# An eight-tile graph-attention pipeline: gathers in threes behind a later sum, and the work ahead of tile 0 in another order

## The chip, the cores and the metric
One Trainium2 chip, eight cores. Each core computes 256 of the 2048 output rows with no exchange between cores. The metric is the device time of the slowest core in microseconds (us).

## The reference
Two graph-attention layers, each with a residual and a layer norm; everything is float32.

```python
def gat0(x, adj):                     # 16 heads of 32
    seq = (x @ W_seq).reshape(N, 16, 32)
    s = leaky_relu(score1[:, :, None] + score2[:, None, :], 0.2) + (1 - adj) * -65500
    hidden = einsum('hij,jhd->ihd', softmax(s), seq).reshape(N, 512)
    return elu(hidden @ W_out + b_out)
def gat1(x, adj):                     # 8 heads of 64, softmax over adj > 0, then elu and a
    ...                               # four-layer perceptron 512-256-128-256-512
x = layernorm(x + gat0(x, adj))
x = layernorm(x + gat1(x, adj))
```

The adjacency matrix (2048 x 2048) has about one entry in 500 set, made symmetric, plus the diagonal: some five neighbours for a row.

## The kernel before
The kernel uses the sparsity. Of layer 0 a core computes only the rows that its own 256 rows reach, at most 1024, in RT = 8 row tiles of 128. For each row tile there are up to 768 edges, six chunks (EC = 6) of 128, one edge per partition.

**Ahead of tile 0.** TensorE projects all 16 node tiles (line 2407, `project`) and ScalarE copies each to `stage`, from which SyncE writes it to the table `rows0` in device memory. Meanwhile GpSimd gathers the adjacency rows of the eight row tiles, VectorE scans them for neighbours (`scan`, line 2073) and counts them, TensorE turns counts into start places (`starts`, line 2452), ScalarE makes two sign rows per tile (`find_bounds`, line 1859), VectorE compares them into a mask, `owner` (`own_between`, line 2102), TensorE uses the mask to give each edge its row's neighbour list (`pick`, line 2470), ScalarE copies that (`copy_picked`) and VectorE makes the neighbours' indices for two tiles at a time (`pick_edges`, lines 2108 to 2117). Which step stands behind which projection is written out by hand in STARTS_BEHIND, PICKS_BEHIND, BOUNDS_BEHIND and DEGREES_BEHIND: the key is the projected tile, the value the row tiles. `sum_degrees` (line 1850, ScalarE, 1.9 us each) counts the row sums for an overflow flag. `factors` makes the row terms of the scores from the gathered `a_reach`; `row_factors` (TensorE, line 2483) spreads them to the edges of a tile, and `add_factors` (VectorE, line 2146) adds up their three bfloat16 parts. Two pairs of PSUM banks take turns in `factors_ps`.

**The loop.** For tile t, GpSimd gathers 768 rows of 528 float32 from `rows0` (`gather_edges`, line 1775: six indirect DMAs, one per chunk, into one of GATHERS = 3 buffers). VectorE makes the scores (`edge_scores`, lines 2159 to 2161), ScalarE their exponentials (`exps`), VectorE weighs the six chunks (`weigh`, line 2168), and TensorE sums the edges into rows (`sum_edges`, lines 2498 and 2501, two matmuls per chunk; semaphore `sum_ready` counts one per tile). VectorE divides (`normalise`, lines 2183 to 2187), TensorE turns the result (`turn_hidden`, line 2507) and multiplies by W_out (`output_rows`, line 2568), VectorE adds the residual and normalises (`residual`, `norm`), and TensorE makes the second layer's rows (`second_rows`, lines 2553 and 2555).

Every engine runs its own instruction stream in a fixed order and waits on semaphores. In iteration t of the loop VectorE does normalise(t-1), residual(t-2), join(t+1), weigh(t+1), norm(t-2), scores1(t-3), edge_scores(t+2). TensorE does turn_hidden(t-1), sum_edges(t), second_rows(t-3), turn_x1(t-2), output_rows(t-1). GpSimd's stream is: adjacency rows, `a_reach` (line 1789), a maximum over partitions, four rows of x (line 1755), gather_edges(0) to (7) with four more x gathers behind tile 4's, then small gathers of places (line 1804), and at the end the second layer's gather of 12 (line 1816, rows of 520 float32), whose score step on VectorE is line 2343 and waits for three gathers at a time. Tile 0's first three chunks have a semaphore of their own (`first_in`, OWN_GROUP = 3) and are scored, raised and weighed apart from the other three.

Of the kernel before, what the change touches and what calls it, by code (L numbers as in the profile page):

```python
# [1329 lines left out]
SPOT_GROUP = 4  # L1330

PLACES_BEHIND, LIST_BEHIND, WA0_BEHIND = 2, 3, 4
STARTS_BEHIND = {6: (0,), 7: (1,), 8: (2,), 9: (3,), 10: (4,), 11: (5,), 12: (6,), 13: (7,)}
PICKS_BEHIND = {10: (0,), 11: (1,), 12: (2,), 13: (3,), 14: (4,), 15: (5, 6, 7)}
BOUNDS_BEHIND = {8: (0,), 9: (1,), 10: (2,), 11: (3,), 13: (4,), 14: (5, 6), 15: (7,)}
# [71 lines left out]
def sparse_path(nc, arrays, tables, flag, out, memory, sems):  # L1407
# [135 lines left out]
    def factors_ps(t):  # L1543

        pair = psum[:, 6 - 2 * (t % 2):8 - 2 * (t % 2), :].rearrange("p b n -> p (b n)")
        return pair[:, FACTORS_AT:FACTORS_AT + EC * FACTORS]
# [119 lines left out]
    with nc.Block() as block:  # L1666
# [74 lines left out]
        def _(pool):  # L1741
# [16 lines left out]
            def gather_edges(t):  # L1758
# [8 lines left out]
                if t == 1:  # L1767
                    pool.wait_ge(factors_added, RT)
                if t == 2:
                    pool.wait_ge(weighted, EC)  # L1770
                if t >= GATHERS:
                    pool.wait_ge(sum_ready, t - GATHERS + 1)
                rows = edge_rows(t % GATHERS, ROW0)
                for c in range(EC):
                    nc.gpsimd.indirect_dma_start(rows[:, c, :], None, tables["rows0"],  # L1775
                                                 Offset(neighbour[:, t, c:c + 1], 0))\
                        .then_inc(first_in if t == 0 and c < OWN_GROUP else edges_in[t % GATHERS], 16)
# [5 lines left out]
            for k in range(ADJ_BUFS, RT):  # L1783
                gather_rows(k)
            pool.wait_ge(a_out, 16)
            for k in range(RT):
                if k == RT // 2:
                    pool.wait_ge(scanned, RT - 1)
                nc.gpsimd.indirect_dma_start(a_reach[:, k, :], None, tables["a_of0"],
                                             Offset(node_u[:, k:k + 1], 0)).then_inc(a_reach_in, 16)  # L1790
            pool.wait_ge(bmax_part_made, 1)
            nc.gpsimd.partition_all_reduce(bmax[:, :], bmax_part[:, :], P, RMAX).then_inc(bmax_made, 1)
            gather_x(0)
# [26 lines left out]
        def _(act):  # L1820
# [58 lines left out]
            for t in range(T):  # L1879
# [10 lines left out]
                if t == TURN_SCORES_AT:  # L1890
# [3 lines left out]
                        .then_inc(scores_copied, 1)  # L1894
                for q in BOUNDS_BEHIND.get(t, ()):
                    find_bounds(q)
                for q in PICKS_BEHIND.get(t, ()):
                    copy_picked(q)
                for q in DEGREES_BEHIND.get(t, ()):
                    sum_degrees(q)  # L1900
            list_own()
            sum_degrees(2)
            sum_degrees(3)
            copy_waT(1)
            copy_wa(1)
            sum_degrees(4)
            sum_degrees(5)
            exps(0, first_score, first_exp, slice(0, OWN_GROUP))
            exps(0, chunks=slice(OWN_GROUP, EC))
            sum_degrees(6)  # L1910
# [78 lines left out]
        def _(dve):  # L1989
# [280 lines left out]
            for q in range(RT + 3):  # L2270
                if q < RT:
                    scan(q)
                if 2 <= q < RT + 2:
# [5 lines left out]
                if q % 2 == 0 and q >= 6:  # L2279
                    pick_edges(q - 6)  # L2280
            factors()
            join(0)
            join(1)
            pick_edges(RT - 2)
            for t in range(RT):
                add_factors(t)
            edge_scores(0, first_score, slice(0, OWN_GROUP))
            weigh(0, first_exp, range(OWN_GROUP))
            edge_scores(0, chunks=slice(OWN_GROUP, EC))
            weigh(0, chunks=range(OWN_GROUP, EC))  # L2290
            own_edges(RT)
# [3 lines left out]
            edge_scores(1)  # L2295
            normalise(0)
# [82 lines left out]
        def _(pe):  # L2379
# [94 lines left out]
            def row_factors(t):  # L2474
# [3 lines left out]
                if t == 1:  # L2478
                    pe.wait_ge(picked_copied, RT)
# [7 lines left out]
            def sum_edges(t):  # L2487
# [4 lines left out]
                if t == 0:  # L2492
                    pe.wait_ge(factors_added, RT)
                    pe.wait_ge(picked_copied, RT)
# [35 lines left out]
            for t in range(RT):  # L2530
                row_factors(t)
            add_and_turn_wa(1)
            own_starts()

# [43 lines left out]
            for t in range(RT + 4):  # L2578
# [4 lines left out]
                if t == 0:  # L2583
                    pick(RT)
# [138 lines left out]
```

## Time and profile before

| what | us |
|---|---|
| median of 3 runs | 318.78 (314.02 to 318.94) |
| the profiled execution | 318.24 |
| its span, core 3, the slowest | 316.5 |
| spans of the other seven cores | 305.3 to 310.3 |
| TensorE matmul busy on core 3 | 235.3 (74% of the span) |
| VectorE busy | 180.6 (57%) |
| ScalarE busy | 102.9 (33%) |
| GpSimd busy | 96.5 (30%) |

A timeline row gives the start, the duration, the engine (PE is TensorE, DVE VectorE, ACT ScalarE, POOL GpSimd), the source line, the operation with output and input tiles, and a count where equal instructions are merged into one row. An indirect DMA's row on GpSimd is the time in which it is issued, not the transfer.

### The profile page before, as it was taken

Reading aid. Unit: us, or ns where it says so; the run is one execution under the profiler, and the core shown is the slowest. Engines: PE = TensorE matmul, PEld = TensorE weight load, DVE = VectorE, ACT = ScalarE, POOL = GpSimd, SP = SyncE. Lnnn points to the kernel's source line nnn. Section 1 sums busy time; section 2 is a strip of 40 time slices with the busy share of each in tenths; the row PEclk is TensorE's granted clock in tenths of the full one; section 3 lists DMA queues with packets and bytes.
Section 4 is the critical chain, followed back from the end, with each engine's and each line's share of the span. In section 5 each row is a group of like instructions: output and inputs, shape, how many; then the busy total and the mean of one; then the engine's idle time right before and its main releaser. Section 6 shows DMA issues by size and latency. Waiting matters only on the chain.

```text
span 316.5 us, 3244 instructions; the slowest of 8 cores (305.3 to 316.5 us)
## 1 busy us (share of the span) xinstructions
PE 235.3 (74%) x1060; PEld 149.4 (47%) x1060; DVE 180.6 (57%) x543; ACT 102.9 (33%) x172; POOL 96.5 (30%) x103
## 2 busy tenths in 40 slices
PE   0667899998576475694996598989899683296860
PEld 0322644344233164572764375848586373174830
DVE  3167579789823975687725647657443523366341
ACT  1011024465307716622206051525336622001240
POOL 0000251103730725774774207542200002750000
PEclk9999699999969555987799599999999988589796
DMA  7999299989981527675786506224000004670001
GB/s 213 287 314 364 83 345 316 329 272 198 247 265 67 121 84 186 161 214 132 177 240 125 168 0 168 74 86 148 34 0 35 36 34 106 186 214 1 0 0 71
DMA packets 23114, 48.25 MB, mean 152 GB/s; under 512 B 7347, under 2 KB 10419, under 8 KB 21686
## 3 DMA queue, kind: packets, MB, share of 16 engines
q0 software_dynamic: 7232, 26.87, 31.1%
q1 hardware_dynamic: 15718, 21.14, 20.9%
q8 instruction: 9, 0.15, 0.2%
q14 instruction: 11, 0.09, 0.1%
q10 hardware_dynamic: 144, 0.01, 0.0%
HBM read 40.36 MB, written 7.12 MB: 150 GB/s over the span
## 4 chain that ended last, share of the span: by engine, by line
PE 42%; DVE 24%; issue 11%; DMA 7%; POOL 6%; ACT 6%; SPq 1%; POOLq 0%; ACTq 0%; DVEq 0%
PE s_psum L2407 10%; PE s_psum L2568 7%; DMA s_consts<-consts 5%; DVE s_feat L2168 4%; PE s_psum L2553 4%; PE s_psum L2555 4%; PE s_psum L2501 4%; PE s_psum L2498 4%; DVE s_found L2073 3%; POOL s_feat L1775 3%; POOL s_feat L1816 3%; PE s_psum L2507 2%; DVE s_adj_buf L2058 2%; PE s_psum L2625 2%; DMA s_feat<-rows,s_own_spot 1%
## 5 line engine op out<-in xcount | busy, mean ns | idle before, releaser
L2407 PE MATMUL s_psum<-s_w_seq,s_feat 128*128 128x512 f32 x128 | 65.3, 660 | 13.1 <-DMA s_feat<-xT 10.5
L1775 POOL DMA_INDIRECT s_feat<-rows,s_neighbour x48 | 48.4, 1008 | 53.5 <-PE s_psum L2501 13.3
L2407 PEld LDWEIGHTS s_psum<-s_w_seq,s_feat 128*128 128x128 f32 x128 | 25.8, 212 | 42.1 <-issue 27.4
L2498 PE MATMUL s_psum<-s_feat,s_joins 128*128 128x256 f32 x96 | 31.9, 417 | 4.1 <-DVE s_feat L2168 4.1
L2168 DVE TENSOR_TENSOR s_feat<-s_feat 128x512 f32<-128x512 f32 x48 | 29.7, 685 | 5.1 <-ACT s_feat L1873 4.5
L2501 PE MATMUL s_psum<-s_feat,s_joins 128*128 128x272 f32 x96 | 32.3, 421 | 0.0
L2568 PE MATMUL s_psum<-s_w_out,s_places 128*128 128x512 f32 x64 | 30.1, 613 | 0.0
L2198 DVE SCALAR_TENSOR_TENSOR s_eb<-s_eb,s_positive 128x512 f32<-128x512 f32 x8 | 5.5, 691 | 39.0 <-ACT s_eb L1948 34.1
L2498 PEld LDWEIGHTS s_psum<-s_feat,s_joins 128*128 128x128 f32 x96 | 19.6, 212 | 8.2 <-issue 4.1
L1748 POOL DMA_INDIRECT s_adj_buf<-adj,s_node_u x8 | 8.0, 994 | 50.2 <-DVE s_node_u L2067 36.5
L2553 PE MATMUL s_psum<-s_w_second,s_x1T 128*128 128x256 f32 x64 | 20.3, 400 | 3.7 <-ACT s_x1T L1923 3.3
L1835 ACT ACTIVATE s_stage<-s_psum 128x512 f32<-128x512 f32 x16 | 9.4, 596 | 40.5 <-PE s_psum L2407 40.5
L2073 DVE FIND_INDEX8 s_found<-s_consts,s_adj_buf 128x8 uint32<-128x520 f32 x32 | 21.6, 696 | 0.0
L2501 PEld LDWEIGHTS s_psum<-s_feat,s_joins 128*128 128x128 f32 x96 | 20.0, 209 | 3.3
L2555 PE MATMUL s_psum<-s_w_second,s_x1T 128*128 128x272 f32 x64 | 20.9, 407 | 0.0
L2568 PEld LDWEIGHTS s_psum<-s_w_out,s_places 128*128 128x128 f32 x64 | 12.2, 199 | 12.5 <-issue 12.3
L1804 POOL DMA_INDIRECT s_own_spot<-spots,s_spot_row x12 | 11.7, 977 | 14.8 <-PE s_psum L2501 12.1
L2553 PEld LDWEIGHTS s_psum<-s_w_second,s_x1T 128*128 128x128 f32 x64 | 12.4, 200 | 7.1 <-ACT s_x1T L1923 3.8
L1947 ACT ACTIVATE s_positive<-s_psum 128x512 f32<-128x512 f32 x8 | 4.8, 597 | 32.2 <-PE s_psum L2569 23.2
L1850 ACT ACTIVATE s_adj_buf<-s_adj_buf 128x2048 f32<-128x2048 f32 x8 | 15.2, 1902 | 0.0
L2611 PE MATMUL s_psum<-s_feat,s_joins 128*128 128x256 f32 x24 | 8.9, 456 | 7.8 <-DVE s_feat L2349 7.2
L2555 PEld LDWEIGHTS s_psum<-s_w_second,s_x1T 128*128 128x128 f32 x64 | 12.8, 199 | 1.9
(197 smaller groups left out, 357.6 us busy)
## 6 DMA issues: line engine op xcount, KB each, us to landing
rows<-s_stage SPq DMA_DIRECT2D x16, 256.0 KB, 5.0
s_feat<-xT SPq DMA_DIRECT2D x3, 1024.0 KB, 16.6
rows<-s_stage SPq DMA_DIRECT2D x8, 260.0 KB, 2.7
s_adj_buf<-adjT SPq DMA_DIRECT2D x2, 1024.0 KB, 15.0
s_w_seq<-w_seq SPq DMA_DIRECT2D x1, 1024.0 KB, 6.7
s_x_reach<-w_seqT SPq DMA_DIRECT2D x1, 1024.0 KB, 15.1
s_x_reach<-w_headsT SPq DMA_DIRECT2D x1, 1024.0 KB
s_w_out<-w_out SPq DMA_DIRECT2D x1, 1024.0 KB
```

Of the source, the lines that this page charges most:

```text
L1775: nc.gpsimd.indirect_dma_start(rows[:, c, :], None, tables["rows0"], Offset(neighbour[:, t, c:c + 1], 0))\
L1804: nc.gpsimd.indirect_dma_start(own_spot[:, o, c:c + 1], None, tables["spots"], Offset(spot_row[:, 0, o, c:c + 1], 0)).then_inc(own_spots_i ...
L1816: nc.gpsimd.indirect_dma_start(edge_rows(o, ROW1)[:, c, :], None, tables["rows1"], Offset(own_spot[:, o, c:c + 1], 0)).then_inc(own_edges_ ...
L1850: nc.scalar.activation(shares, shares, ACT.Sign, accum_out=degree[:, q:q + 1]).then_inc(degree_made, 1)
L2073: last = nc.vector.max_index(found[:, i * PICKS:(i + 1) * PICKS], const("ones")[:, 0:PICKS], adj_share(q, i))
L2168: nc.vector.tensor_tensor(v, v, rows[:, c, D:ROW0].unsqueeze(2).broadcast_to([P, L0.H, L0.DH]), ALU.mult)\
L2407: last = nc.tensor.matmul(psum[:, t % 2, :], xT_all[:, t, k, :], w_seq[:, k, :], start=(k == 0), stop=(k == KT - 1))
L2498: nc.tensor.matmul(psum[:, 4 + 2 * (t % 2), 0:HALF], joins[:, t % 2, c, :], rows[:, c, 0:HALF], start=(c == 0), stop=(c == EC - 1))
L2501: last = nc.tensor.matmul(psum[:, 5 + 2 * (t % 2), 0:ROW0 - HALF], joins[:, t % 2, c, :], rows[:, c, HALF:ROW0], start=(c == 0), stop=(c = ...
L2553: nc.tensor.matmul(psum[:, 2, 0:HALF], x1T[:, k, :], w_second[:, k, 0:HALF], start=(k == 0), stop=(k == KT - 1))
L2555: last = nc.tensor.matmul(psum[:, 3, 0:HALF + 2 * L1.H], x1T[:, k, :], w_second[:, k, HALF:], start=(k == 0), stop=(k == KT - 1))
L2568: nc.tensor.matmul(psum[:, 1, :], hT[:, k, :], w_out[:, k, :], start=(k == 0), stop=False)
```

## The change
Four things are done.

1. `gather_edges` waits for other things. Tile 1's gather waits until three chunks of tile 0 are weighed (before: until all eight tiles' factors were added). From tile 2 on a gather waits for sum_ready at t - GATHERS + 2 (before: tile 2 for the six weighed chunks of tile 0, and from tile 3 on sum_ready at t - GATHERS + 1). After the third DMA of each tile GpSimd waits until those three have landed.
2. The first four gathers of x go ahead of `a_reach`'s eight, and these wait, after the third and the sixth, until all issued so far have landed (before: one wait for scan 6 after the fourth).
3. The hand-written order behind the projections changes for starts, picks and bounds of the later tiles.
4. Fewer factors come ahead of tile 0. On VectorE two are added before the first scores, two behind them, 4 and 5 behind tile 0, 6 and 7 behind tile 1's scores; `pick_edges` of tiles 4 to 7 comes behind tile 0. On TensorE row_factors(0), pick(7), row_factors(1) are followed by the second layer's vectors, and row_factors(6) and (7) stand behind sum_edges(0). Their PSUM banks are 6 and 7 and 0 and 1 by turns (before 6, 7 and 4, 5). ScalarE's row sums spread out behind tile 0's exponentials.

```diff
+PACED = 3
-STARTS_BEHIND = {6: (0,), 7: (1,), 8: (2,), 9: (3,), 10: (4,), 11: (5,), 12: (6,), 13: (7,)}
-PICKS_BEHIND = {10: (0,), 11: (1,), 12: (2,), 13: (3,), 14: (4,), 15: (5, 6, 7)}
-BOUNDS_BEHIND = {8: (0,), 9: (1,), 10: (2,), 11: (3,), 13: (4,), 14: (5, 6), 15: (7,)}
+STARTS_BEHIND = {6: (0,), 7: (1,), 8: (2,), 9: (3,), 10: (4,), 11: (5,), 13: (6,), 14: (7,)}
+EARLY_FACTORS = 6
+PICKS_BEHIND = {10: (0,), 11: (1,), 12: (2,), 13: (3,), 14: (4, 5), 15: (6,)}
+BOUNDS_BEHIND = {8: (0,), 9: (1,), 10: (2,), 11: (3,), 12: (4,), 13: (5, 6), 14: (7,)}
...
     def factors_ps(t):
-        pair = psum[:, 6 - 2 * (t % 2):8 - 2 * (t % 2), :].rearrange("p b n -> p (b n)")
+        first = (6, 0)[t % 2]
+        pair = psum[:, first:first + 2, :].rearrange("p b n -> p (b n)")
...
                 pool.wait_ge(edges_made, t // 2 + 1)
                 if t == 1:
-                    pool.wait_ge(factors_added, RT)
-                if t == 2:
-                    pool.wait_ge(weighted, EC)
-                if t >= GATHERS:
-                    pool.wait_ge(sum_ready, t - GATHERS + 1)
+                    pool.wait_ge(weighted, OWN_GROUP)
+                if t >= 2:
+                    pool.wait_ge(sum_ready, t - GATHERS + 2)
                 rows = edge_rows(t % GATHERS, ROW0)
                 for c in range(EC):
+                    if c == OWN_GROUP and t == 0:
+                        pool.wait_ge(first_in, 16 * OWN_GROUP)
+                    elif c == OWN_GROUP:
+                        pool.wait_ge(edges_in[t % GATHERS],
+                                     16 * (EC * (t // GATHERS) + (OWN_GROUP if t % GATHERS else 0)))
                     nc.gpsimd.indirect_dma_start(rows[:, c, :], None, tables["rows0"],
...
+            gather_x(0)
             pool.wait_ge(a_out, 16)
             for k in range(RT):
-                if k == RT // 2:
-                    pool.wait_ge(scanned, RT - 1)
+                if k and k % PACED == 0:
+                    pool.wait_ge(a_reach_in, 16 * k)
                 nc.gpsimd.indirect_dma_start(a_reach[:, k, :], None, tables["a_of0"],
...
-            gather_x(0)
             for t in range(RT):
                 gather_edges(t)
...
@@ ScalarE, behind the projections
             list_own()
+            copy_waT(1)
+            copy_picked(RT - 1)
+            copy_wa(1)
             sum_degrees(2)
+            exps(0, first_score, first_exp, slice(0, OWN_GROUP))
             sum_degrees(3)
-            copy_waT(1)
-            copy_wa(1)
-            sum_degrees(4)
-            sum_degrees(5)
-            exps(0, first_score, first_exp, slice(0, OWN_GROUP))
             exps(0, chunks=slice(OWN_GROUP, EC))
-            sum_degrees(6)
+            for q in range(4, RT - 1):
+                sum_degrees(q)
...
@@ VectorE
-                if q % 2 == 0 and q >= 6:
+                if q in (6, 8):
                     pick_edges(q - 6)
             factors()
+            own_between(RT - 1)
             join(0)
+            add_factors(0)
+            add_factors(1)
+            edge_scores(0, first_score, slice(0, OWN_GROUP))
+            add_factors(2)
+            add_factors(3)
+            weigh(0, first_exp, range(OWN_GROUP))
             join(1)
-            pick_edges(RT - 2)
-            for t in range(RT):
-                add_factors(t)
-            edge_scores(0, first_score, slice(0, OWN_GROUP))
-            weigh(0, first_exp, range(OWN_GROUP))
             edge_scores(0, chunks=slice(OWN_GROUP, EC))
             weigh(0, chunks=range(OWN_GROUP, EC))
+            for t in range(4, EARLY_FACTORS):
+                add_factors(t)
+            pick_edges(RT - 4)
+            pick_edges(RT - 2)
             own_edges(RT)
             own_edges(RT + 1)
             own_between(RT)
             own_between(RT + 1)
             edge_scores(1)
+            for t in range(EARLY_FACTORS, RT):
+                add_factors(t)
             normalise(0)
...
@@ TensorE
-            for t in range(RT):
-                row_factors(t)
+            row_factors(0)
+            pick(RT - 1)
+            row_factors(1)
             add_and_turn_wa(1)
             own_starts()
+            for t in range(2, EARLY_FACTORS):
+                row_factors(t)
...
                 if t == 0:
+                    for n in range(EARLY_FACTORS, RT):
+                        row_factors(n)
                     pick(RT)
                     pick(RT + 1)
```

## Rows read from the trace of the kernel before

**Rows 1.** Spans and mean granted clock by core (of full speed); the slowest core.
```profile
core 3: 316.5 us, clock 0.872
```

**Rows 2.** The page's part 4, the chain that ended last, shares by engine.
```profile
PE 42%; DVE 24%; issue 11%; DMA 7%; POOL 6%; ACT 6%; SPq 1%; POOLq 0%; ACTq 0%; DVEq 0%
```

**Rows 3.** TensorE's timeline, 139 to 219 us: start us, us, engine, line, operation.
```profile
139.93 0.62 PE L2501 MATMUL s_psum<-s_feat,s_joins 128*128 128x272 f32 x2
...
188.80 0.62 PE L2501 MATMUL s_psum<-s_feat,s_joins 128*128 128x272 f32 x2
...
203.54 0.62 PE L2501 MATMUL s_psum<-s_feat,s_joins 128*128 128x272 f32 x2
...
212.96 0.66 PE L2507 MATMUL s_psum<-s_consts,s_stage 128*128 128x128 f32 x4
...
218.33 0.62 PE L2501 MATMUL s_psum<-s_feat,s_joins 128*128 128x272 f32 x2
```

**Rows 4.** One iteration: busy PE, PEld, DVE, ACT, POOL; clock, DMA, GB/s.
```profile
204.20:219.00 14.80, 13.90 (x58) 9.83 (x57) 9.51 (x24) 5.82 (x9) 3.86 (x4) 1.00 0.40 123
```

**Rows 5.** GpSimd, 76 to 198 us; in brackets idle time before and its end.
```profile
76.10 0.95 POOL L1789 DMA_INDIRECT s_a_reach<-a_of,s_node_u  x1 [17.02 <-DMA a_of<-s_ab]
...
103.85 0.94 POOL L1775 DMA_INDIRECT s_feat<-rows,s_neighbour  x1 [12.96 <-DMA rows<-s_stage]
...
117.48 0.94 POOL L1775 DMA_INDIRECT s_feat<-rows,s_neighbour  x1 [5.88 <-DVE s_edge_factors L2146]
...
190.18 1.34 POOL L1775 DMA_INDIRECT s_feat<-rows,s_neighbour  x1 [13.27 <-PE s_psum L2501]
...
196.68 0.95 POOL L1775 DMA_INDIRECT s_feat<-rows,s_neighbour  x1 [0.27 <-issue]
```

**Rows 6.** VectorE's timeline inside the loop, 193 to 196 us.
```profile
193.84 0.25 DVE L2159 TENSOR_TENSOR s_score<-s_feat,s_edge_factors 128x96 f32<-128x96 f32 x1
...
195.14 0.69 DVE L2187 TENSOR_TENSOR s_stage<-s_psum,s_rec 128x512 f32<-128x512 f32 x1
```

**Rows 7.** Timeline of GpSimd and VectorE, the second layer's gather, 266 to 279 us.
```profile
266.95 0.96 POOL L1816 DMA_INDIRECT s_feat<-rows,s_own_spot  x1 [0.91 <-DMA rows<-s_stage]
...
273.04 0.94 POOL L1816 DMA_INDIRECT s_feat<-rows,s_own_spot  x1 [0.27 <-issue]
273.30 0.18 DVE L2343 TENSOR_TENSOR s_score<-s_feat,s_psum 128x24 f32<-128x24 f32 x1 [5.68 <-DMA s_feat<-rows,s_own_spot]
...
278.36 0.18 DVE L2343 TENSOR_TENSOR s_score<-s_feat,s_psum 128x24 f32<-128x24 f32 x1 [2.27 <-DMA s_feat<-rows,s_own_spot]
```

**Rows 8.** Core 7's DMA issues, the 4-byte gather: count, us to landing.
```profile
s_own_spot<-spots,s_spot_row POOLq DMA_INDIRECT x12, 2.9
```

**Rows 9.** TensorE's timeline, turn and sum of tile 2 after an idle time.
```profile
148.50 1.12 PE L2507 MATMUL s_psum<-s_consts,s_stage 128*128 128x128 f32 x4 [4.20 <-DVE s_stage L2187]
149.41 1.06 PE L2498 MATMUL s_psum<-s_feat,s_joins 128*128 128x256 f32 x2
...
156.34 0.62 PE L2501 MATMUL s_psum<-s_feat,s_joins 128*128 128x272 f32 x2
```

**Rows 10.** Timeline of TensorE and VectorE around scan 7, 89 to 97 us.
```profile
89.31 0.59 PE L2452 MATMUL s_psum<-s_count,s_consts 128*128 128x1 f32 x2 [5.52 <-DVE s_count L2086]
...
89.76 6.53 PE L2407 MATMUL s_psum<-s_w_seq,s_feat 128*128 128x512 f32 x8
...
90.85 0.55 DVE L2102 TENSOR_TENSOR s_owner<-s_bounds 128x768 bf16<-128x768 bf16 x1
```

**Rows 11.** VectorE's timeline between the factor reductions and tile 0's normalisation.
```profile
110.77 5.95 DVE L2146 TENSOR_REDUCE s_edge_factors<-s_psum 128x192 f32<-128x576 f32 x8
...
126.41 0.15 DVE L2095 CAST s_carried<-s_psum 128x1 f16<-128x1 f32 x1
...
130.30 0.56 DVE L2102 TENSOR_TENSOR s_owner<-s_bounds 128x768 bf16<-128x768 bf16 x1 [1.10 <-ACT s_bounds L1859]
...
132.08 0.69 DVE L2187 TENSOR_TENSOR s_stage<-s_psum,s_rec 128x512 f32<-128x512 f32 x1
```

More of the change, by code:

```diff
@@ L1894, in _ @@
                         .then_inc(scores_copied, 1)
+                for q in PICKS_BEHIND.get(t, ()):
+                    copy_picked(q)
                 for q in BOUNDS_BEHIND.get(t, ()):
                     find_bounds(q)
-                for q in PICKS_BEHIND.get(t, ()):
-                    copy_picked(q)
                 for q in DEGREES_BEHIND.get(t, ()):
@@ L2269, in _ @@
             split_bias()
-            for q in range(RT + 3):
+            for q in range(RT + 2):
                 if q < RT:
                     scan(q)
-                if 2 <= q < RT + 2:
+                if q >= 2:
                     own_edges(q - 2)
@@ L2478, in row_factors @@
                 if t == 1:
-                    pe.wait_ge(picked_copied, RT)
+                    pe.wait_ge(v_copied, T)
                 if t >= 2:
@@ L2492, in sum_edges @@
                 if t == 0:
+                    pe.wait_ge(picked_copied, RT)
+                if t == 1:
                     pe.wait_ge(factors_added, RT)
-                    pe.wait_ge(picked_copied, RT)
                 pe.wait_ge(joins_made, t + 1)
```

## The prediction
> **What bounds the kernel now.** I read the spans of the eight cores first, then the chain that ended last, then the timelines of each engine ahead of tile 0 and inside the loop over the eight row tiles. Core 3 ends last [rows 1]. The profiled execution took 318.24 us against its span of 316.5, so 1.7 us lie around the span; the median of the runs shown, 318.78, is 0.5 above that execution. The chain names TensorE most [rows 2]. The reader is to see three things in the timelines.
>
> First, TensorE's pitch. Call sum(t) the twelve matmul pairs of lines 2498 and 2501 for tile t. Sum(5) ends at 204.16 and sum(6) at 218.95 [rows 3]: 14.8 us per tile, of which TensorE works 13.9 at the full clock [rows 4]. From the end of sum(1), 140.55, to that of sum(6) it is 78.4 us, and from there to the end of the span 97.5.
>
> Second, the gather of a tile runs beside that. It is six indirect DMAs, some 1.22 us apart; those of tile 7 start at 190.18, 0.8 us after sum(4) ends at 189.42, and the last is issued by 197.63 [rows 3, 5].
>
> Third, VectorE's fixed order. In iteration t of the loop at line 2297 edge_scores(t+2) is the last call, and normalise(t) is the first of the next iteration; from the start of the one to the end of the other it is 2.0 us, 193.84 to 195.83 [rows 6]. TensorE, once its other work of an iteration is done, comes to turn_hidden(t), which needs normalise(t), and sum(t+1) stands behind it. So whatever edge_scores(t+2) waits for, sum(t+1) waits for.
>
> **The change, part by part: the loop.** The line that decides is the wait of gather_edges on sum_ready: t - GATHERS + 1 from t = 3 on becomes t - GATHERS + 2 from t = 2 on. One sum counts per tile, so the gather of tile t+2 waits for sum(t), where it waited for sum(t-1), the one that frees its buffer. It starts one tile later. A further wait splits it: three issues, then until those three have landed, then three more. Queued behind these waits on GpSimd are only later gathers and, after tile 4's, the second four of x, which nobody needs sooner; but edge_scores(t+2) needs all six.
>
> What three gathers cost until a reader can start is shown by the last gather of the kernel, in a quiet stretch: first issue at 266.95, VectorE's wait for the third ends at 273.30 [rows 7], 6.35 us. Two threes are 12.7, and 0.3 for GpSimd's gap before its next issue [rows 5] makes 13.0. Low bound: a gather of only 4-byte elements needs 2.9 us to land [rows 8]; behind two issues of 1.22 that is 5.3 per three. High bound: with earlier ones in flight the sixth lands 5.3 after its issue, 273.04 to 278.36 [rows 7], which gives 7.7. I stay with the row of like size.
>
> The new cycle, from the end of sum(t) to the end of sum(t+1), is then: 0.8 to the first issue; 13.0 for the two threes; 2.0 for edge_scores(t+2) and normalise(t); 0.1 to TensorE; then the turn and the sum. With no idle time before them these took 6.0, 212.96 to 218.95 [rows 3]. TensorE's other work in an iteration is 13.9 less 6.0, about 8 us, so of the 15.9 before the turn it idles about 8. After an idle time of 4.2 turn and sum took 8.5, 148.50 to 156.96 [rows 9]; the first pairs took 1.06 in place of 0.59, so the clock had fallen to its lower level, 1.2 GHz. I take 8.5. Sum: 0.8 + 13.0 + 2.0 + 0.1 + 8.5 = 24.4 us.
>
> VectorE's weigh(t+1), residual and norm have their inputs before the wait and fit into the idle stretch: cost 0 while it lasts; without it they are the 9.5 us of VectorE work per tile in [rows 4], still under 14.8. The delay acts on sum(2) to sum(6), five cycles; sum(7) needs no further gather, and the tail keeps its 97.5. Five cycles are 122.0 in place of 78.4: **+43.6 us**.
>
> The Trainium skill's "DMA: Bandwidth & Descriptors", section "Anatomy of one DMA — SWDGE (gpsimd) path", prices such a DMA at about 2.0 us plus its bytes over 436 GB/s. An estimate by that page: one of 270,336 bytes lands after 2.6 us, three after 5.1, and the cycle would be 21.9. The trace does not agree: its three took 6.35 in a quiet stretch, and the measurement decides.
>
> **The part ahead of tile 0.** TensorE waits 5.52 us for the count of scan 7 before project(14) [rows 10]. With starts(7) moved behind project(14) that project can start 5.5 us earlier. But project(15) now stands behind pick(4), pick(5) and starts(7). Pick(4) waits for the mask that VectorE makes after scan 7, at 90.85 [rows 10], and pick(5) for two signs and one more mask, some 2.5 us on. That puts project(15) near 94 against 96.3, and as TensorE was idle just before, it should take nearer the 6.5 us that project(14) took [rows 10]. So the last projected rows leave as before: 0, between a gain of 2.5 (full clock) and a loss of 2.
>
> The first four x gathers, 4.6 us of GpSimd, move ahead of a_reach. They were hidden in GpSimd's wait of 12.96 us before 103.85 and stay hidden in its wait of 17.02 before 76.10 [rows 5]. The waits put into a_reach hold about 2 us each (3 to land, less an issue) and are over by about 93, before factors() asks. Cost 0; without that cover, 4.
>
> Gather 0 then starts at 103.85 as before, and its first three are there at 110.3. Six of the eight factor reductions, 5.95 us in all from 110.77 [rows 11], no longer stand ahead of the first scores. Scores 0.7, exponential 0.4, two reductions 1.5 and three weighings 1.9 give three weighted chunks at about 114.8, so gather 1 starts 2.7 before its old 117.48 [rows 5]. The second three are there at 117.0; weighing ends at 120.2 and sum(0) at about 121, some 9 earlier.
>
> That does not reach sum(1). VectorE goes on in order: factors 4 and 5 1.5, two pick_edges 3.5, then from own_edges to the last owner mask 4.45 (126.41 to 130.86 [rows 11], paced by ScalarE's signs), ending at 129.7. Gather 1 has landed by 127.8. Then edge_scores(1) 0.8, factors 6 and 7 1.5, normalise(0) 1.2: 133.2, and the old one ended at 132.77 [rows 11]. **+0.4 us**; between -3 and +4 by the bounds above. Tile 2's gather, free after gather 1, lands near 138.5, about when VectorE comes to it: 0.
>
> **Total.** 316.5 + 43.6 + 0.4 + 1.7 = 362.2; I say 362.
>
> **Rivals.**
> A. The threes land faster, or the clock recovers sooner. At 5.3 per three the cycle is 2.1 shorter: 352. With turn and sum at 6.0: 350. For it: the tiny gathers; the old sums show the low clock only in their first half. Against it: the reader of [rows 7] waited longer. (The skill's page named above leans this way: 350.)
> B. A longer cycle. Turn and sum wholly at the lower level, twice 6.0, are +3.5 per cycle: 380. Threes at 7.7 are +2.7: 376. For it: TensorE idles longer than in any row shown. Against it: it was back at full speed within one sum [rows 9].
> C. The loop keeps its pitch of 14.8, because the later gather lands beneath TensorE's other work; sum(0)'s 9 us may then be won: 309 to 318. It decides from this point: from the sum's end to the landing at most 8.8 - 2.1 = 6.7 us. Six bare issues take 7.45, 190.18 to 197.63, without a landing [rows 5]. The rows speak against it.
> D. The new waits are met when reached and do nothing: 318. But a three is issued in 3.4 us and lands after 6.35, and sum(t) runs long after gather t+1 has been issued, whose last is out 7.5 after sum(t-1) [rows 5] while sum(t) ends 14.8 after it.
>
> **How the numbers follow.** Main case (a cycle of 23.3 to 25.6: 356 to 368) 0.55; A 0.17; B 0.21; C 0.04; D 0.03. The range, 346 to 380, runs from A with a front gain of 3 to B's cold end. About 2% is what a measurement of this kernel can tell from no change. C gives the 0.03 of faster and a part of same, D the rest of same, 0.04 together; all others are slower by 8% and more, 0.93.
>
> **What would show it.** In the changed profile: GpSimd idle about 3 us after each third gather, put down to a landing; the first gather of tiles 3 to 7 within 1 us after a sum; edge_scores of tiles 3 to 7 waiting; TensorE idle some 8 us before each turn_hidden and its granted clock at the lower level after it; sum ends about 24 us apart; sum(1) ending near 141. It would be wrong with a cycle under 20 us, with an edge_scores that doesn't wait, or with sum(1) ending before 137 or after 145.

## The result, and the profile after

The changed kernel took 374.75 us (median of 4 runs, 372.01 to 376.87) against 318.27 for the kernel before it (314.02 to 318.94): a ratio of 1.1858, 95% interval 1.1681 to 1.2036. It is slower, and 12.7 us slower than the 362 predicted: inside the range of 346 to 380, but outside the main case's 356 to 368. In some executions of the kernels below, the cores of one half of the chip run some per cent longer at a lower granted clock; the times given are those of the other executions.

The profiled execution took 376.87 us against its span of 375.1. First the spans of the cores, then the chain that ended last, then three rows of the waits of the slowest core (us in total, times, longest).

```profile
core 2: 375.1 us, clock 0.819
core 3: 372.0 us, clock 0.823
core 4: 366.8 us, clock 0.838
...
core 7: 361.7 us, clock 0.845
```

```profile
PE 37%; issue 20%; DVE 16%; DMA 13%; POOL 6%; ACT 3%; SPq 2%; POOLq 0%; DVEq 0%; ACTq 0%
```

```profile
PE s_psum L2522 <- DVE s_stage L2193: 72.7, 6, 15.9
POOL s_feat L1781 <- PE s_psum L2516: 66.7, 5, 16.6
...
POOL s_feat L1781 <- DMA s_feat<-rows,s_neighbour: 30.9, 8, 4.3
```

Against [rows 2] the chain has DMA at 13% where it had 7. The three waits are the change: TensorE waits ahead of turn_hidden (L2522) for normalise (L2193), 72.7 us in six times; GpSimd waits five times for a sum (L2516), and eight times, once per tile, for its own third gather.

One cycle on core 4, one of the six cores whose threes came near the predicted time, as the timelines of GpSimd, VectorE and TensorE show it (start us, us, engine, line, operation; idle time before and its end):

```profile
170.41 0.94 POOL L1781 DMA_INDIRECT s_feat<-rows,s_neighbour  x1 [14.21 <-PE s_psum L2516]
...
176.99 0.94 POOL L1781 DMA_INDIRECT s_feat<-rows,s_neighbour  x1 [3.14 <-DMA s_feat<-rows,s_neighbour]
...
194.76 0.94 POOL L1781 DMA_INDIRECT s_feat<-rows,s_neighbour  x1 [9.29 <-PE s_psum L2516]
```

```profile
184.11 0.26 DVE L2165 TENSOR_TENSOR s_score<-s_feat,s_edge_factors 128x96 f32<-128x96 f32 x1 [15.16 <-DMA s_feat<-rows,s_neighbour]
...
185.42 0.69 DVE L2193 TENSOR_TENSOR s_stage<-s_psum,s_rec 128x512 f32<-128x512 f32 x1
```

```profile
169.03 0.62 PE L2516 MATMUL s_psum<-s_feat,s_joins 128*128 128x272 f32 x2
...
186.16 1.12 PE L2522 MATMUL s_psum<-s_consts,s_stage 128*128 128x128 f32 x4 [12.32 <-issue]
187.07 1.06 PE L2513 MATMUL s_psum<-s_feat,s_joins 128*128 128x256 f32 x2
...
193.37 0.62 PE L2516 MATMUL s_psum<-s_feat,s_joins 128*128 128x272 f32 x2
```

Read it as the prediction's sum. The sum before ends at 169.65 and the first gather starts 0.76 later (predicted 0.8). The first three take 6.58 to the start of the fourth gather, the second three 7.12 to the start of the scores: 13.7 (13.0). Scores and normalise end at 186.11, 2.0 on (2.0); turn and sum take 7.83, from 186.16 to 193.99, their first pairs at 1.06 where full speed is 0.59 (8.5). In all 24.3 (24.4). Where [rows 3] had 14.8 per tile, the four cores 4 to 7 start their gathers 23.9 to 24.4 apart from tile 3's to tile 7's.

The slowest core is another matter. The windows between the sum ends of core 2, sum(1) to sum(6) (us, busy PE, PEld, DVE, ACT, POOL; clock, DMA share, GB/s):

```profile
140.98:167.57 26.59, 12.38 (x39) 8.39 (x39) 13.14 (x26) 3.44 (x7) 5.67 (x6) 0.68 0.26 61
167.57:195.61 28.04, 12.12 (x43) 8.38 (x41) 9.30 (x20) 5.33 (x8) 9.45 (x10) 0.70 0.40 96
195.61:223.00 27.39, 15.60 (x58) 11.38 (x58) 9.55 (x22) 5.82 (x9) 5.67 (x6) 0.75 0.33 69
223.00:249.60 26.60, 16.45 (x59) 11.93 (x59) 9.55 (x22) 5.82 (x9) 5.66 (x6) 0.74 0.28 72
249.60:280.50 30.90, 16.03 (x58) 11.62 (x57) 10.25 (x30) 5.82 (x9) 13.22 (x14) 0.72 0.45 112
```

Five cycles are 139.5 us here where 122.0 were predicted: +17.5. The tail from 280.50 to the span's end is 94.6 (97.5): -2.9. Sum(1) ends at 140.98 (about 141), and 1.8 lie around the span (1.7). Together 14.6 to 14.7, which is 376.87 less 362.2. The whole miss of the profiled run lies in the length of a cycle on this core. Turn and sum have no part in it: for sum(2) to sum(6) they took 8.6, 7.9, 7.9, 8.7 and 8.4, of 8.5 predicted. It is the threes: those of tiles 3 to 7 took 84.0 us together, where five times 13.0 is 65. Tile 4's:

```profile
168.33 0.94 POOL L1781 DMA_INDIRECT s_feat<-rows,s_neighbour  x1 [16.23 <-PE s_psum L2516]
...
175.66 0.94 POOL L1781 DMA_INDIRECT s_feat<-rows,s_neighbour  x1 [3.89 <-DMA s_feat<-rows,s_neighbour]
```

```profile
185.63 0.26 DVE L2165 TENSOR_TENSOR s_score<-s_feat,s_edge_factors 128x96 f32<-128x96 f32 x1 [19.13 <-DMA s_feat<-rows,s_neighbour]
```

7.33 and 9.97 for the same two threes that took core 4 6.58 and 7.12. Core 3 does the same, and in this execution only these two. It is not always they that end last: of the four executions, cores 2 and 3 were the slowest in two (375.1 and 373.0 us for the slower of them), and core 4 in the other two (370.2 and 372.9), of which there is no trace.

### The profile page after: what moved, and what is told of

Read it like the earlier page. It is cut to its first block, busy times and chain, and to the rows that moved or that the text cites. A ratio compares the mean times of both kernels' runs of the same rounds, so it can differ in the third digit from the quotient of the medians.

```text
span 375.1 us, 3243 instructions; the slowest of 8 cores (361.7 to 375.1 us)
## 1 busy us (share of the span) xinstructions
PE 234.6 (63%) x1060; PEld 152.1 (41%) x1060; DVE 180.6 (48%) x543; ACT 103.1 (27%) x172; POOL 93.8 (25%) x103
## 3 DMA queue, kind: packets, MB, share of 16 engines
HBM read 40.36 MB, written 7.12 MB: 127 GB/s over the span
## 4 chain that ended last, share of the span: by engine, by line
PE 37%; issue 20%; DVE 16%; DMA 13%; POOL 6%; ACT 3%; SPq 2%; POOLq 0%; DVEq 0%; ACTq 0%
PE s_psum L2421 7%; PE s_psum L2513 6%; PE s_psum L2516 6%; DMA s_feat<-rows,s_neighbour 6%; POOL s_feat L1781 4%; DMA s_consts<-consts 4%; DVE s_found L2079 3%; PE s_psum L2586 3%; PE s_psum L2522 3%; PE s_psum L2573 2%; PE s_psum L2571 2%; POOL s_feat L1822 2%; DVE s_adj_buf L2064 2%; SPq L1687 2%; PE s_psum L2645 1%
## 5 line engine op out<-in xcount | busy, mean ns | idle before, releaser
L1781 POOL DMA_INDIRECT s_feat<-rows,s_neighbour x48 | 46.2, 963 | 109.0 <-PE s_psum L2516 66.7
L2421 PE MATMUL s_psum<-s_w_seq,s_feat 128*128 128x512 f32 x128 | 63.2, 642 | 13.2 <-DMA s_feat<-xT 12.2
L2522 PE MATMUL s_psum<-s_consts,s_stage 128*128 128x128 f32 x32 | 8.0, 398 | 72.7 <-DVE s_stage L2193 72.7
L2165 DVE TENSOR_TENSOR s_score<-s_feat,s_edge_factors 128x96 f32<-128x96 f32 (+1 forms) x9 | 2.2, 247 | 77.4 <-issue 52.3
L2513 PE MATMUL s_psum<-s_feat,s_joins 128*128 128x256 f32 x96 | 36.1, 464 | 1.6 <-DVE s_feat L2174 1.6
L2516 PE MATMUL s_psum<-s_feat,s_joins 128*128 128x272 f32 x96 | 35.5, 457 | 0.0
L2522 PEld LDWEIGHTS s_psum<-s_consts,s_stage 128*128 128x128 f32 x32 | 5.1, 198 | 74.7 <-DVE s_stage L2193 74.3
L2513 PEld LDWEIGHTS s_psum<-s_feat,s_joins 128*128 128x128 f32 x96 | 22.1, 241 | 7.0 <-DVE s_feat L2174 2.1
L2516 PEld LDWEIGHTS s_psum<-s_feat,s_joins 128*128 128x128 f32 x96 | 22.5, 235 | 4.4
L1929 ACT ACTIVATE s_places<-s_psum 128x512 f32<-128x512 f32 x8 | 4.8, 596 | 62.6 <-PE s_psum L2522 62.6
L1841 ACT ACTIVATE s_stage<-s_psum 128x512 f32<-128x512 f32 x16 | 9.4, 594 | 34.6 <-PE s_psum L2421 34.6
L1945 ACT ACTIVATE s_stage<-s_psum 128x512 f32<-128x512 f32 x8 | 4.8, 595 | 43.4 <-PE s_psum L2573 43.4
L1856 ACT ACTIVATE s_adj_buf<-s_adj_buf 128x2048 f32<-128x2048 f32 x8 | 15.2, 1899 | 0.0
## 6 DMA issues: line engine op xcount, KB each, us to landing
s_feat<-xT SPq DMA_DIRECT2D x3, 1024.0 KB, 17.5
```

The costliest lines, as they stand in the source:

```text
L1841: nc.scalar.activation(stage[:, t % STAGES, 0:D], psum[:, t % 2, :], ACT.Copy).then_inc(v_copied, 1)
L1856: nc.scalar.activation(shares, shares, ACT.Sign, accum_out=degree[:, q:q + 1]).then_inc(degree_made, 1)
L2421: last = nc.tensor.matmul(psum[:, t % 2, :], xT_all[:, t, k, :], w_seq[:, k, :], start=(k == 0), stop=(k == KT - 1))
L2513: nc.tensor.matmul(psum[:, 4 + 2 * (t % 2), 0:HALF], joins[:, t % 2, c, :], rows[:, c, 0:HALF], start=(c == 0), stop=(c == EC - 1))
L2516: last = nc.tensor.matmul(psum[:, 5 + 2 * (t % 2), 0:ROW0 - HALF], joins[:, t % 2, c, :], rows[:, c, HALF:ROW0], start=(c == 0), stop=(c = ...
L2522: last = nc.tensor.transpose(psum[:, bank, k * P:(k + 1) * P], src[:, k * P:(k + 1) * P], const("ident"))
```

## The experiments

Two parts of the change work in the loop: the later wait on the sum ("late") and the pause after the third gather ("threes"). The first four runs take them apart.

**before_late.** The kernel before, with the one wait and nothing else.

```diff
-                if t == 2:
-                    pool.wait_ge(weighted, EC)
-                if t >= GATHERS:
-                    pool.wait_ge(sum_ready, t - GATHERS + 1)
+                if t >= 2:
+                    pool.wait_ge(sum_ready, t - GATHERS + 2)
```

> The kernel before with one wait changed: each gather from tile 2 on waits for the sum one tile later; nothing else. Theory 'late start' makes it as slow as the same wait in the changed kernel without pauses: 355 to 366 us, with TensorE idle about 6 us before each turn. Rival 'it takes the new order too': under 335.

Measured 355.36 and 357.01 us: some 38 of the 56 us come from this one wait.

**late_only.** The changed kernel without the pause.

```diff
-                    if c == OWN_GROUP and t == 0:
-                        pool.wait_ge(first_in, 16 * OWN_GROUP)
-                    elif c == OWN_GROUP:
-                        pool.wait_ge(edges_in[t % GATHERS], ...)
```

> The changed kernel without the pause after the third DMA; each gather still waits for the sum one tile later. Theory 'late start': from the sum's end 0.8, six issues 7.3 and a landing some 4 after the last begins, about 11 to 12 in place of the 14.5 measured, then 2.1 and 8.5: cycles of 22 us in place of 24.3, 10 to 13 us less than the changed kernel: 360 to 366. Rival 'the pauses cost it': near the kernel before, 318 to 330.

Measured 356.31 (355.28 to 357.28), under the 360 to 366 expected. Beside before_late that leaves no difference for the re-ordered front, and the pause costs 18.4 in the presence of the late start. The first four cycles are 20.5 to 24.4 us, where two threes gave 24 and more, and the fifth, that of tile 7, is 24 to 28, where it was 27 to 31.

**threes_only.** The changed kernel with the old starts (the first edit reversed), the pause kept.

> The changed kernel with the old start of each gather (tile 2 behind tile 0's six weighed chunks, tile t behind sum(t-3)); the pause after the third DMA stays, and so does the new order ahead of tile 0. Theory 'late start': the landing, 0.8 + 13 to 14 us after the sum that starts the gather, comes before the next sum ends 14.8 us on, so edge_scores waits a few us that TensorE's other work hides: 317 to 324 us. Rival 'the pauses cost it': each holds GpSimd about 3 us, eight tiles, and with the slower landings most of the loss stays: 345 or more.

Measured 326.95 to 328.77, above the 317 to 324 expected. Two things are in it. On cores 4 to 7 ScalarE stood still once or twice in the loop, for 5 to 11 us, which the timeline of core 7 puts down to nothing that the core did:

```profile
220.34 0.60 ACT L1947 ACTIVATE s_stage<-s_psum 128x512 f32<-128x512 f32 x1 [10.26 <-remote]
```

Cores 1 to 3 have no such stop and still span 313.5 to 317.8 us, against 303.7, 300.9 and 303.9 for the same cores of front_only, below, from which this kernel differs by the pause alone. VectorE's timeline on core 1 shows where it goes, at the scores of tile 3:

```profile
151.39 0.26 DVE L2167 TENSOR_TENSOR s_score<-s_feat,s_edge_factors 128x96 f32<-128x96 f32 x1 [6.95 <-issue]
```

The gathers follow each other closely here, so the pauses add up: tile 3's starts at 135.41 where front_only's starts at 129.26, and its six are there 16.0 us later. The scores wait for them ahead of normalise(1), and sum(2) ends at 161.2 against 151.7; the lag stays at that from there on. So the pause costs about 10 us on this core even with the old starts, by the same wait in VectorE's order, and 13 to 17 on cores 2 and 3, whose scores of tile 5 waited as well (4.4 and 6.3 us). With the late start behind it, it is 18.4. The expectation had put all of these waits beneath TensorE's other work.

**front_only.** Both taken back: only the re-ordered part ahead of tile 0.

> The changed kernel with both taken back: old starts of the gathers, no pause after the third DMA; left are the new order ahead of tile 0 and the a_reach and x gathers. Theory: sum(0) ends 7 to 9 us earlier than before but sum(1) does not, as VectorE's fixed order holds normalise(0): 316 to 320 us. Rival 'the earlier sum(0) carries through': 308 to 312. Rival 'the front itself costs': 325 or more.

Measured 316.82 (316.22 to 317.89), no different from the kernel before. In the traced execution it is cores 4 to 7 that set this time: they span 311.6 to 314.8 us, cores 0 to 3 300.9 to 303.9. On cores 4 to 7 ScalarE stood still within the first tiles, as the timeline of core 5 shows:

```profile
143.75 0.41 ACT L1871 ACTIVATE s_picked_sb<-s_psum 128x108 f32<-128x108 f32 x2 [13.59 <-remote]
```

On cores 0 to 3, without such a stop, the front leaves a few us: in the kernel before, the seven cores other than the slowest span 305.3 to 310.3. It had won some 10 to 13 at sum(0) on these four; core 2's timeline of TensorE, in which sum(0) ends near 118, shows where the rest goes:

```profile
124.76 0.49 PE L2481 MATMUL s_psum<-s_carried,s_owner 128*128 128x18 f16 x12 [6.36 <-DVE s_owner L2105]
...
128.00 1.11 PE L2519 MATMUL s_psum<-s_consts,s_stage 128*128 128x128 f32 x4 [2.75 <-DVE s_stage L2190]
```

TensorE is early and idles 9.1 us before sum(1), for the owner masks and normalise of VectorE.

The next question: the late start costs so much because edge_scores(t+2) stands ahead of normalise(t) in VectorE's order (the third reading of the prediction). If that is so, moving it behind takes most of the loss away though the gathers start as late as ever.

**late_behind.** The changed kernel, both waits in it, with edge_scores just ahead of the weighing that uses it.

```diff
                 if 0 <= t - 1 < RT:
                     join(t + 1)
...
+                if 3 <= t + 1 < RT:
+                    edge_scores(t + 1)
                 if t + 1 < RT:
                     weigh(t + 1)
...
-                if 1 <= t and t + 2 < RT:
-                    edge_scores(t + 2)
```

> The changed kernel, gathers as late and in threes as there; only VectorE's loop order differs: edge_scores(t+1) stands behind residual(t-2) and join, just ahead of weigh(t+1), so normalise(t) no longer stands behind a wait for a gather. Theory 'the loss comes through VectorE's order': TensorE gets its turn at once, the landing 14.6 us after a sum is followed by scores and weighing (5 us) for the sum after next; norm comes at about 20, some 2 after TensorE asks: a cycle of about 16.7 in place of 24 to 27: 328 to 342 us. Rival 'the gathers themselves bound the loop (GpSimd and the transfers)': above 360.

Measured 337.12 to 338.57 us in place of 374.75: 36 us come back. The timeline of VectorE on core 4 shows the new order, in which scores no longer wait in front of normalise (L2193):

```profile
176.18 0.69 DVE L2204 SCALAR_TENSOR_TENSOR s_eb<-s_eb,s_positive 128x512 f32<-128x512 f32 x1 [8.81 <-ACT s_eb L1954]
...
179.53 0.25 DVE L2165 TENSOR_TENSOR s_score<-s_feat,s_edge_factors 128x96 f32<-128x96 f32 x1
...
185.74 0.69 DVE L2193 TENSOR_TENSOR s_stage<-s_psum,s_rec 128x512 f32<-128x512 f32 x1
193.86 0.69 DVE L2204 SCALAR_TENSOR_TENSOR s_eb<-s_eb,s_positive 128x512 f32<-128x512 f32 x1 [7.43 <-ACT s_eb L1954]
```

One cycle is 17.7 us, 176.18 to 193.86. The scores of tiles 4 to 6 start with no idle time, so there the landing no longer ends last (those of tile 3 still waited 5 to 9 us for it, those of tile 7 1.5 to 4); normalise follows soon behind the weighing. VectorE waits 7 to 9 us at the residual instead, for the exponential of ScalarE (L1954).

**threes_behind** and **front_behind.** The same move in threes_only and in front_only, to see whether the new order is good without the late start.

> The changed kernel with the old starts of the gathers, still in threes, and edge_scores moved behind residual as in late_behind. Theory: the only cost that threes had with old starts (327) was edge_scores waiting ahead of normalise; now no gather is waited for, cycle 14.8: 310 to 318 us. Rival 'threes cost by what they do to the transfers': stays at 325 or more.

> As threes_behind, but without the pause after the third DMA. Theory: in front_only (316.8) edge_scores waited for gathers of tiles 2 to 4 only, some 2 to 4 us in all, so 311 to 317 us. Rival 'pacing keeps ScalarE from its pauses, so threes_behind is the faster of the two by 4 us or more'.

Both expectations missed. Threes_behind took 325.96 to 326.37, about what threes_only took; front_behind took 327.44 and 327.91, slower than front_only's 316.82. The rival in front_behind's expectation, that pacing makes threes_behind the faster by 4 us or more, is not borne out: they are 1.6 apart. The move is no improvement in itself: it helps only where the scores' input is late. TensorE's timeline on core 2 of front_behind shows its price:

```profile
166.91 0.66 PE L2519 MATMUL s_psum<-s_consts,s_x_reach 128*128 128x128 f32 x4 [2.08 <-DVE s_x_reach L2213]
182.88 0.79 PE L2519 MATMUL s_psum<-s_consts,s_x_reach 128*128 128x128 f32 x4 [2.08 <-DVE s_x_reach L2213]
200.61 0.66 PE L2519 MATMUL s_psum<-s_consts,s_x_reach 128*128 128x128 f32 x4 [2.14 <-DVE s_x_reach L2213]
```

A tile takes 16.0, then 17.7 us where it took 14.8 [rows 3], though all gathers are early: the scores now stand ahead of the end of norm, which TensorE's turn of x1 needs, and it idles 2.1 us for it. I had priced the moved 0.8 us of VectorE at nothing. This run has stops of ScalarE too (13.4 us on core 7), as front_only has, so of its 11 us over front_only only the pitch is explained.

**net_later.** On core 4 tile 7's second three took 11.54 us in the changed kernel where tiles 3 to 6 took 6.45 to 7.12. The DMA issues of that core between 240 and 264 us (KB each) hold the perceptron's weights, which SyncE issues behind the third tile of the second layer's table, 1.5 MB with the biases (the expectation below says 2.4). The two largest:

```profile
s_w_seq<-w1T SPq DMA_DIRECT2D x1, 512.0 KB
s_w_seq<-w4T SPq DMA_DIRECT2D x1, 512.0 KB
```

```diff
-NET_BEHIND = 2
+NET_BEHIND = 5
```

> The changed kernel with the perceptron's weights loaded behind the second layer's rows of tile 5, not 2. Theory: in the changed kernel tile 7's second three gathers took 9.7 to 12.3 us on all eight cores against 6.5 to 7.1 for tiles 3 to 6 of most, because these 2.4 MB now move at the same time; without them 3 to 5 us less: 369 to 372. Rival 'tile 7's gather is slow for another reason (spots, last tile)': no change, 374 to 376.

Measured 366.24 to 369.87. On all eight cores tile 7's second three is back to 6.6 to 7.2 us, from 9.7 to 12.3. On core 2 it runs from GpSimd's fourth gather to VectorE's scores:

```profile
249.03 0.94 POOL L1781 DMA_INDIRECT s_feat<-rows,s_neighbour  x1 [4.03 <-DMA s_feat<-rows,s_neighbour]
```

```profile
255.66 0.26 DVE L2165 TENSOR_TENSOR s_score<-s_feat,s_edge_factors 128x96 f32<-128x96 f32 x1 [10.34 <-issue]
```

The collision is real and worth about 5 us: the fifth cycle is 5 to 7 us shorter on six cores, and 1 to 2 on cores 0 and 6.

**pairs.** How much of a three is a fixed landing, and how much the bytes? The changed kernel with a pause after the second and after the fourth gather.

```diff
-                    elif c == OWN_GROUP:
+                    elif c in (2, 4):
```

> The changed kernel, but GpSimd waits for a landing after the second and after the fourth gather of a tile in place of after the third: three twos instead of two threes, the same bytes. Theory 1: what a wait costs is a fixed landing behind the last issue. A three takes 6.4 to 7.5 us in the changed kernel, of which two issues of 1.22 are 2.4; a two then takes 5.2 to 6.3, three of them 15.6 to 18.9 in place of 12.8 to 15.0, and a cycle is 2.8 to 3.9 us longer: over five cycles +14 to +20, 388 to 395 us, with a bit more for tiles 0 and 1, whose gathers are also split. Theory 2: the second three is slow because eight cores' gathers share a limit on bytes, so that the time goes by the bytes and not by the waits: cycles as in the changed kernel, 372 to 378 us.

Measured 391.03 to 393.66 us, within the first theory's 388 to 395. Core 4's timeline of GpSimd:

```profile
180.88 0.95 POOL L1783 DMA_INDIRECT s_feat<-rows,s_neighbour  x1 [14.42 <-PE s_psum L2518]
...
186.01 0.95 POOL L1783 DMA_INDIRECT s_feat<-rows,s_neighbour  x1 [2.93 <-DMA s_feat<-rows,s_neighbour]
...
191.31 0.95 POOL L1783 DMA_INDIRECT s_feat<-rows,s_neighbour  x1 [3.10 <-DMA s_feat<-rows,s_neighbour]
```

A two takes 5.1 to 5.3 us where a three took 6.6 to 7.1: one issue of 1.25 less, and little besides. The gathers of tiles 3 to 7 start mostly 26.9 to 27.6 apart, some 3.1 more than the 24.1 of cores 4 to 7 of the changed kernel. Each pause costs about 3 us of idle GpSimd, whether it follows two gathers or three.

**own_later.** Is the front's lead lost only to the own edges' work? Front_only with own_edges, own_between and pick_edges(8) behind the scores and the weighing of tile 1, and ScalarE's and TensorE's parts of it as well.

```diff
             pick_edges(RT - 2)
-            own_edges(RT)
-            own_edges(RT + 1)
-            own_between(RT)
-            own_between(RT + 1)
             edge_scores(1)
```

> The kernel with both new waits taken back (old starts, six gathers in one go: 316.82 us), and with the work on the own edges (own_edges, own_between, bounds and picks of 8 and 9, pick_edges(8)) moved behind tile 1's scores and weighing on VectorE, ScalarE and TensorE. In that kernel sum(0) ends some 9 us earlier than in the kernel before, but TensorE then idles about 9 us ahead of sum(1), which ends only at 137 against 140.5, because VectorE does the own edges' work first. Theory: that work alone holds sum(1); moved away, sum(1) ends 3 to 6 us earlier again and the end follows: 311 to 314 us. Rival: the lead is lost later in the loop, to TensorE's own pitch with the moved work in it or to the gathers, whose starts hang on the sums' ends: 315 to 319 us.

Measured 315.92 and 317.56: the rival's 315 to 319, not the theory's 311 to 314. VectorE's timeline on core 0:

```profile
124.03 0.26 DVE L2164 TENSOR_TENSOR s_score<-s_feat,s_edge_factors 128x96 f32<-128x96 f32 x1 [3.96 <-DMA s_feat<-rows,s_neighbour]
```

With the own edges gone, VectorE is at the scores of tile 1 four us too early: the landing takes their place, and turn_hidden(0) starts at 127.41 where it did at 129.23 on the same core of front_only. The work that was moved then stands in the loop, and turn_hidden(1) starts at 142.49 against 142.91. Of what sum(0) gains, the landing and then the moved work take nearly all when the own edges' work is taken out of the way.

## Why the prediction was right, and where it missed

**The bound and the line that decides: right.** TensorE's pitch of 14.8 was broken by the gather that starts one tile later and by edge_scores ahead of normalise. Before_late shows the first (38 us from one wait), late_behind the second (36 us back from a move in VectorE's order, with the starts as late as before).

**The cycle's terms.** 0.8, 2.0 and 0.1 came out as predicted. Turn and sum from the low clock were 7.3 to 8.9 over the eight cores, for 8.5; behind idle times of 8.6 to 15.9 us their first pairs ran at the lower level of the clock, 1.2 GHz, and their last ones at full speed again (0.62 us for a pair of L2516), as after the 4.2 of [rows 9]. Rival B's cold end did not happen. The 78.4 us that the five cycles replace hold, on core 3 of the kernel before, a stop of ScalarE of 9.0 us: its sum(4) came 22.3 behind sum(3), where six of the other cores have 14.8 to 15.2. The 362 does not hang on that, since it is also 141 + 122 + 97.5 + 1.7; the split into a loss of 43.6 does.

**The step that failed: "two threes are 12.7".** The mechanism was right, the size of this term was off, most of all on the cores that ended last in the traced execution. Six of eight cores took 13.1 to 14.4 us for it in the cycles of tiles 3, 5 and 6, of 13.0 predicted. Cores 2 and 3 took 14.8 to 16.7, and 17.1 to 17.3 for tile 4's, where the others took 13.5 to 14.4. And tile 7's second three took 9.7 to 12.3 on all cores. I took the price from [rows 7], a stretch in which nothing else moves, and added nothing for other traffic.

Of tile 7 net_later shows the cause: the perceptron's weights. In the kernel before they moved after the last gather of the loop, and my prediction looked at SyncE's queue in none of the stretches. A gather that starts some 60 us later meets what was issued behind other steps.

Of cores 2 and 3 the cause is not shown by an experiment, but the traces agree on one. These two started the gathers of tiles 3 to 6 within 0.7 us of each other, and tile 7's within 1.2; in the other three couples (0 and 1, 4 and 5, 6 and 7) the partners were 2.5 to 5.5 us apart. Being in step with a core of another couple did nothing: core 7 started tile 3's gather at the same moment as core 2, 141.75 and 141.74, and was done in 13.1 us where core 2 took 15.1. In before_late cores 2 and 3 were again in step (1.0 us or less from tile 3 on), and again the only ones whose gathers were slow: from the last issue to the scores 5.2 to 8.4 us in the cycles of tiles 3, 5 and 6, against 4.2 to 5.5 elsewhere. In net_later and pairs no couple was closer than 1.7 us from tile 3 on, and no core stood out. In late_behind it was another couple, cores 0 and 1, that were in step (0.5 us or less from tile 3 on), and it was their threes that were slow: 16.5 and 16.9 us for tile 3, 13.4 to 14.8 on the other six cores. GpSimd and VectorE on core 0 of that run, the gather's start and the scores that wait for it:

```profile
144.09 1.26 POOL L1781 DMA_INDIRECT s_feat<-rows,s_neighbour  x1 [6.47 <-PE s_psum L2516]
160.59 0.26 DVE L2165 TENSOR_TENSOR s_score<-s_feat,s_edge_factors 128x96 f32<-128x96 f32 x1 [8.92 <-DMA s_feat<-rows,s_neighbour]
```

The windows below are of equal length and equal rate, first core 2 and then core 4 of the changed kernel; the third is core 2 of before_late:

```profile
196.00:214.00 18.00, 7.36 (x28) 4.37 (x26) 1.08 (x6) 3.56 (x5) 5.67 (x6) 0.76 0.50 105
```

```profile
196.00:214.00 18.00, 8.80 (x30) 5.59 (x30) 5.08 (x14) 5.46 (x8) 4.73 (x5) 0.72 0.40 105
```

```profile
183.00:199.00 16.00, 9.85 (x39) 6.50 (x37) 0.99 (x5) 3.56 (x5) 5.66 (x6) 0.90 0.64 118
```

At the same 105 GB/s core 2's DMA engines are busy 0.50 of the time and core 4's 0.40; in before_late core 2 has 0.64 at 118 GB/s and the other six cores 0.41 to 0.49. The packets themselves take longer. The Trainium skill's "HBM Reference", section "Specifications (TRN2)", says that the two NeuronCores of a domain share the bandwidth of their memory. The traces would fit that if 0 and 1, and 2 and 3, are such pairs, which no run here shows. What stays open: no run set the cores' distance on purpose.

**Ahead of tile 0.** Sum(1) was to end near 141 and ended at 140.98 on core 2. That it fits to a tenth is luck, as terms on the way moved against each other. The waits in a_reach did not hold 2 us but 4.8, and the last of it was issued at 99.45 in place of 93:

```profile
89.94 0.94 POOL L1796 DMA_INDIRECT s_a_reach<-a_of,s_node_u  x1 [4.81 <-DMA s_a_reach<-a_of,s_node_u]
...
98.20 0.94 POOL L1796 DMA_INDIRECT s_a_reach<-a_of,s_node_u  x1 [4.84 <-DMA s_a_reach<-a_of,s_node_u]
...
101.12 0.96 POOL L1781 DMA_INDIRECT s_feat<-rows,s_neighbour  x1 [0.16 <-issue]
```

Gather 0 went straight behind it, with no cover left (idle 0.16). On core 2 it was still no later than the 103.85 of [rows 5], but on cores 4 to 7 it started 3.1 to 4.6 us later than on the same cores of the kernel before: the 0 of this term did not hold there. And the lead of sum(0) was lost as told, to VectorE's order:

```profile
118.98 0.62 PE L2516 MATMUL s_psum<-s_feat,s_joins 128*128 128x272 f32 x2
126.78 0.49 PE L2484 MATMUL s_psum<-s_carried,s_owner 128*128 128x18 f16 x12 [6.66 <-DVE s_owner L2108]
133.03 1.12 PE L2522 MATMUL s_psum<-s_consts,s_stage 128*128 128x128 f32 x4 [5.77 <-DVE s_stage L2193]
...
140.36 0.62 PE L2516 MATMUL s_psum<-s_feat,s_joins 128*128 128x272 f32 x2
```

Sum(0) ends at 119.6 (about 121), the own masks end at 126.7 (129.7), but gather 1's second three, split by the new wait, lands only at 129.6 (127.8), so VectorE waits 2.9 us for it and normalise ends at 133.0 (133.2).

**The signs.** GpSimd idles 3.0 to 4.3 us after a third gather (3); TensorE ahead of turn_hidden 8.6 to 15.9 (8). The early cycles idle longer since second_rows has not begun there, so TensorE's other work is 4 us and not 8; the cycle's length does not feel that. The cycle of 21.9 us, for threes of 5.1, that the prediction estimated from the Trainium skill's "DMA: Bandwidth & Descriptors" came nowhere: the shortest three of the changed kernel's loop took 6.3.

**The rivals.** A asked for threes of 5.3, C for a landing 6.7 us behind the sum, D for waits that are met: none came. The measured time is that of B's second half, 376 for threes of 7.7, which had been held less likely than the main case. Cores 2 and 3 show such threes, 7.4 to 8.4 on average in the cycles of tiles 3, 5 and 6; but B expected them from earlier gathers of the same core in flight, and that is not the cause found here.

## What to carry to other kernels

When a fixed order puts the reader of a transfer ahead of work that another engine needs, a late transfer costs its whole latency in each cycle; moving the reader behind that work gave back 36 of 56 us here, and lengthened a tile from 14.8 to 16 us and more where the transfer was early. A pause for a landing left GpSimd idle for 3 to 5 us each time, after two gathers as after three. And a transfer that is moved must be priced with the traffic of its new place, on the core that meets most of it: the slowest of eight sets the time.

## What the hardware showed that I had not expected

A gather whose bytes and issues are the same took 13.1 to 14.4 us on six cores and 14.8 to 16.7 on two that were in step. ScalarE stood still for 5 to 14 us at a time, on several cores of one half of the chip at about the same moment, in front_only (up to 13.6 us), front_behind (13.4) and threes_only (10.6), and in the kernel before as well (9.0 us on its cores 2 and 3). No core of the changed kernel, of before_late or of late_only shows such a stop. Most of these stretches hold one packet of an instruction queue. In front_only and the kernel before it came amid heavy gather traffic (71 to 87% of the DMA engines' time), which would fit an instruction's load that waits behind the gathers; in threes_only the gather queue took only 4 to 7% meanwhile, which does not. The cause is open.
